# Bucket keys and a sort ramp read from PSUM, count columns sharing a bank, and a 512/270 split of the first sort, in a graph layer with routed experts

**Profiler page.** One profiled execution on the slowest core, in us unless ns is written; L12 is line 12 of the kernel. 1 busy time (PEld: TensorE's weight loads), 2 busy tenths in 40 slices (PEclk: granted clock), 3 DMA queues, 4 the chain that ended last, 5 costly groups with the idle time before them and its releaser, 6 DMA issues. The chain is left out here.

```text
span 2995.0 us, 61130 instructions
## 1 busy us (share of the span) xinstructions
PE 2501.6 (84%) x14573; PEld 1553.9 (52%) x14574; DVE 1777.3 (59%) x5446; ACT 1259.9 (42%) x1998; POOL 2125.4 (71%) x2083
## 2 busy tenths in 40 slices
PE   6899997669999998898858878888788888598995
PEld 2455553225545544454425555555555555377774
DVE  8877777775555555555446666666666766522221
ACT  7387771337667665666502112111112211144443
POOL 0377776776777777777777777777777776267775
PEclk9999999779999999999969999999999998699998
DMA  5011102344333333333344444444444443145543
GB/s 173 2 44 36 45 26 76 102 151 120 107 106 110 109 105 101 108 107 104 109 116 129 128 121 130 130 126 127 122 130 130 131 126 110 40 66 79 82 79 52
DMA packets 175616, 298.87 MB, mean 100 GB/s; under 512 B 49155, under 2 KB 120836, under 8 KB 175494
## 3 DMA queue, kind: packets, MB, share of 16 engines
q0 software_dynamic: 103936, 234.01, 30.1%
q10 hardware_dynamic: 49718, 41.41, 4.4%
q1 hardware_dynamic: 21840, 22.20, 2.3%
HBM read 255.56 MB, written 41.90 MB: 99 GB/s over the span
## 5 line engine op out<-in xcount | busy, mean ns | idle before, releaser
L447 POOL DMA_INDIRECT ring<-split_rows,live x782 | 793.9, 1015 | 265.3 <-issue 233.4
L447 POOL DMA_INDIRECT over<-split_rows,gather_row x782 | 771.3, 986 | 238.1 <-issue 231.4
L1678 PE MATMUL bank<-over,over 128*128 128x393 f16 x5248 | 905.7, 332 | 17.4 <-ACT over L621 13.7
L1678 PEld LDWEIGHTS bank<-over,over 128*128 128x128 f16 x5248 | 510.6, 98 | 389.3 <-ACT over L621 14.4
L621 ACT ACTIVATE over<-live,live 128x788 f16<-128x788 f16 x588 | 504.1, 938 | 252.2 <-PE bank L1678 182.0
L1754 PE MATMUL bank<-over,dense 128*128 x976 | 289.5, 399 | 150.3 <-SPq L535 75.2
L408 POOL DMA_INDIRECT list<-sort,sort x254 | 267.8, 1054 | 188.8 <-DVE sort L1006 106.3
L1754 PE MATMUL bank<-ring,dense 128*128 x976 | 290.2, 406 | 123.6 <-SPq L535 74.0
L1755 PE MATMUL bank<-ones_col,dense 128*128 128x1 f16 x1952 | 332.0, 170 | 0.0
L1022 DVE TENSOR_SCALAR over<-iota_cols,live,live 128x128 f32<-128x128 f16 x784 | 233.9, 351 | 140.1 <-PE bank L1678 140.1
L621 ACT ACTIVATE over<-live,sort 128x788 f16<-128x788 f16 x264 | 233.7, 942 | 79.9 <-PE bank L1678 73.6
(11 more groups left out here) (307 smaller groups left out, 3551.0 us busy)
## 6 DMA issues: line engine op xcount, KB each, us to landing
norm<-in_x SPq DMA_DIRECT2D x20, 640.0 KB
ring<-split_rows,live POOLq DMA_INDIRECT x782
over<-split_rows,gather_row POOLq DMA_INDIRECT x782, 2.7
split_rows<-over SPq DMA_DIRECT2D x10, 640.0 KB, 3.4
dense<-in_x ACTq DMA_DIRECT2D x50, 128.0 KB
dense<-in_edge_means ACTq DMA_DIRECT2D x50, 128.0 KB
out<-dense ACTq DMA_DIRECT2D x25, 256.0 KB, 2.5
routed_rows<-dense ACTq DMA_DIRECT2D x25, 256.0 KB
```

Source lines behind the costliest of these rows:

```text
L447: g.indirect_dma_start(out=rings[d][:, i % ring_slots[d], :], out_offset=None, in_=table[:], in_offset=bass.IndirectOffsetOnAxis(ap=gather ...
L1678: ins = t.matmul(bank[h][:, 0:HS + 1], rows_(half), slots(h), start=False, stop=False, skip_group_check=True)
```

**Starting point.**

| what | number |
|---|---|
| median of three runs | 2994.25 us (2994.16 to 2998.76) |
| profiled execution: its time, its span | 2996.77 us, 2995.0 us |
| busy over the span: PE, DVE, ACT, POOL | 2501.6, 1777.3, 1259.9, 2125.4 us |
| first sort, 300 to 350 us: PE, DVE, ACT, POOL busy | 50.00, 37.84, 39.80, 38.48 us of 50 |
| first pass of gathers, 900 to 1200 us: the same | 270.57, 170.11, 193.34, 230.01 us of 300 |
| second pass of gathers, 2000 to 2200 us: the same | 162.92, 132.55, 37.47, 152.77 us of 200 |

**Reference program.**

```python
xl = x @ W.T + b
msgs = xl[src]
agg = segment_sum(msgs, dst, num_segments=6250)
cnt = segment_sum(ones, dst, num_segments=6250)
mean = agg / maximum(cnt, 1.0)[:, None]
```

**Modification.**

- The first sort takes 512 tiles and the scatter 270, and `row_scales` comes after two turns of the sort instead of three.
- After those two turns VectorE copies the ramp `iota_cols` into a PSUM bank, and makes the first sort's later step columns from that copy. The words, and the second sort, still read `iota_cols` from SBUF.
- `node_key` leaves SBUF: the two keys lie in PSUM bank 7 in the first direction and in bank 5 in the second.
- The counts, which had banks 5 and 7, become columns 0 and 1 of bank 5, and in the second direction column 0 of bank 2, the bank of `n_bank`. So clearing a count waits until the column of the bucket before has been read (`inv_ready`), or until `n_bank` has been (`pre_new_ready`).

```diff
-SORTED_TILES = 528
+SORTED_TILES = 512
...
-FIRST_TURNS = 3
+FIRST_TURNS = 2
...
-        node_key = sb("node_key", [P, 2, P], F32)
...
-        sums, counts = (banks[4], banks[6]), (banks[5], banks[7])
+        sums = (banks[4], banks[6])
+        counts = ((banks[5][:, 0:1], banks[5][:, 1:2]), (banks[2][:, 0:1],))
+        node_keys = [bank[:, 0:2 * P].rearrange("p (a m) -> p a m", a=2) for bank in (banks[7], banks[5])]
+        iota_bank = banks[7].bitcast(F16)[:, 0:STEPS]
...
-            def sort_step(d, t, i, words, slots):
+            def sort_step(d, t, i, words, slots, iota):
...
-                    ins = e.tensor_scalar(slots, iota_cols[:], slot_of[d][:, bass.ds(t, 1)], 2.0,
+                    ins = e.tensor_scalar(slots, iota, slot_of[d][:, bass.ds(t, 1)], 2.0,
                                           ALU.is_le, ALU.mult)
...
-            first_groups(0, FIRST_TURNS)
+            first_groups(0, FIRST_TURNS, iota_cols[:])
             row_scales()
+            v.wait_ge(S["fold_done"], 2)
+            step(e.tensor_copy(banks[7][:, 0:STEPS // 2], iota_cols[:].bitcast(F32)))
             for s_ in range(LN_GROUPS):
-                first_groups(FIRST_TURNS + s_ * ROW_TURNS, FIRST_TURNS + (s_ + 1) * ROW_TURNS)
+                first_groups(FIRST_TURNS + s_ * ROW_TURNS, FIRST_TURNS + (s_ + 1) * ROW_TURNS, iota_bank)
                 low_rows(s_)
...
-                e.tensor_scalar(node_key[:, k, :], iota_cols[:, 0:P], bucket_key[:, bass.ds(j, 1)], None, ALU.add
+                e.tensor_scalar(node_keys[d][:, k, :], iota_cols[:, 0:P], bucket_key[:, bass.ds(j, 1)], None, ALU.add
                                 ).then_inc(S["key_ready"], 1)
...
-                        node_key[:, k:k + 1, :].to_broadcast([P, BATCH, P]),
+                        node_keys[d][:, k:k + 1, :].to_broadcast([P, BATCH, P]),
                         ALU.is_equal).then_inc(S["node_onehot_ready"], 1)
...
-                t.matmul(counts[k][:, 0:1], zeros16[:, 0:P], ones_col[:], start=True, stop=False,
+                if not (isinstance(j, int) and j == 0):
+                    pe.sem_inc(S["turn"], 1)
+                    pe.wait_ge(S["pre_new_ready" if d else "inv_ready"], j)
+                t.matmul(counts[d][k], zeros16[:, 0:P], ones_col[:], start=True, stop=False,
                          skip_group_check=True)
...
+            pe.wait_ge(S["decoded"], 4)
             for o in range(2):
                 turn_a(0, o)
                 bucket_sum(1, o)
```

More of the change, by code:

```diff
@@ L1035, in later_groups @@
                         sort_step(1, r * (sum(BURST) * TURN * GROUP) + (g * GROUP + i), i, row_word[:, buf, :],
-                                  slot_step[:, buf, :])
+                                  slot_step[:, buf, :], iota_cols[:])
             def decode_rows(d):
@@ L1087, in decode_receivers, with first_groups @@
                 v.wait_ge(S["decoded"], 2 * d + 2)
-            def first_groups(first, last):
+            def first_groups(first, last, iota):
                 with v.Fori(first, last) as r:
@@ L1095, in first_groups @@
                             k = g_ * GROUP + i
-                            sort_step(0, r * SORT_BUFS + k, i, row_word[:, k, :], slot_step[:, k, :])
-            first_groups(0, FIRST_TURNS)
+                            sort_step(0, r * SORT_BUFS + k, i, row_word[:, k, :], slot_step[:, k, :], iota)
+            first_groups(0, FIRST_TURNS, iota_cols[:])
             row_scales()
+            v.wait_ge(S["fold_done"], 2)
+            step(e.tensor_copy(banks[7][:, 0:STEPS // 2], iota_cols[:].bitcast(F32)))
             for s_ in range(LN_GROUPS):
-                first_groups(FIRST_TURNS + s_ * ROW_TURNS, FIRST_TURNS + (s_ + 1) * ROW_TURNS)
+                first_groups(FIRST_TURNS + s_ * ROW_TURNS, FIRST_TURNS + (s_ + 1) * ROW_TURNS, iota_bank)
                 low_rows(s_)
@@ L1140, in bucket_mean @@
                 v.wait_ge(S["bucket_done"], j + (d * BUCKETS + 1))
-                e.tensor_scalar(has_edge[:, bass.ds(j, 1)], counts[k][:, 0:1], 1.0, None, ALU.min)
-                e.tensor_scalar(inv_count[:, 0:1], counts[k][:, 0:1], 1.0, LO_SCALE, ALU.max, ALU.mult
+                e.tensor_scalar(has_edge[:, bass.ds(j, 1)], counts[0][k], 1.0, None, ALU.min)
+                e.tensor_scalar(inv_count[:, 0:1], counts[0][k], 1.0, LO_SCALE, ALU.max, ALU.mult
                                 ).then_inc(S["inv_step"], 1)
@@ L1241, in out_means @@
                 v.wait_ge(S["bucket_done"], j + (BUCKETS + 1))
-                e.tensor_scalar(inv_count[:, 0:1], counts[0][:, 0:1], 1.0, LO_SCALE, ALU.max, ALU.mult
+                e.tensor_scalar(inv_count[:, 0:1], counts[1][0], 1.0, LO_SCALE, ALU.max, ALU.mult
                                 ).then_inc(S["inv_step"], 1)
-                e.tensor_scalar(flags[:, 0:2, 1:2], counts[0][:, 0:1].rearrange("p (a o) -> p a o", o=1).to_broadcast([P, 2, 1]),
+                e.tensor_scalar(flags[:, 0:2, 1:2], counts[1][0].rearrange("p (a o) -> p a o", o=1).to_broadcast([P, 2, 1]),
                                 1.0, None, ALU.min)
@@ L1427, in next_key @@
             def next_key(j, k):
-                e.tensor_scalar(node_key[:, k, :], iota_cols[:, 0:P], bucket_key[:, bass.ds(j, 1)], None, ALU.add
+                e.tensor_scalar(node_keys[1][:, k, :], iota_cols[:, 0:P], bucket_key[:, bass.ds(j, 1)], None, ALU.add
                                 ).then_inc(S["key_ready"], 1)
@@ L1443, in visit @@
                                                                             ).to_broadcast([P, BATCH, P]),
-                        node_key[:, k:k + 1, :].to_broadcast([P, BATCH, P]),
+                        node_keys[1][:, k:k + 1, :].to_broadcast([P, BATCH, P]),
                         ALU.is_equal).then_inc(S["node_onehot_ready"], 1)
@@ L1754, in visit @@
                         summed = t.matmul(sums[k][:, :], oh, rows, start=False, stop=False, skip_group_check=True)
-                        ins = t.matmul(counts[k][:, 0:1], oh, ones_col[:], start=False, stop=False,
+                        ins = t.matmul(counts[d][k], oh, ones_col[:], start=False, stop=False,
                                        skip_group_check=True)
@@ L1766, in bucket_sum @@
                 visit(hi, False)
-                t.matmul(counts[k][:, 0:1], zeros16[:, 0:P], ones_col[:], start=False, stop=True,
+                t.matmul(counts[d][k], zeros16[:, 0:P], ones_col[:], start=False, stop=True,
                          skip_group_check=True).then_inc(S["bucket_done"], 1)
```

**After the run.** Change in run time: -1.4%.

The changed kernel takes 2954.32 us (median of four runs, 2945.02 to 2955.10) against 2994.2 us: a ratio of 0.9859, 95% interval 0.9845 to 0.9873, or about 40 us less. Its profiled execution took 2953.69 us and has a span of 2951.9 us, 43.1 less than before; the profiled execution of the kernel before was 2.6 us above its median.

A forecast was written before the change was run, and what follows sets the result against it. GpSimd's gathers were taken to pace both passes and TensorE to bound the first sort. The terms 7 + 32 + 18 - 5 = 52 us saved gave 2942 us, with a range of 2905 to 2980.

The forecast's parts named there:

- The first pass's term: First pass of gathers: keys in PSUM remove the comparisons' share, some two thirds of 51 us hold-up, saving about 32 us.
- The second pass's term: Second pass of gathers: keys in PSUM remove some two thirds of 28 us hold-up, saving about 18 us.
- The new waits: Waits on the counts, on TensorE: usually other work there; 5 us charged, including what TensorE doesn't follow in the first pass.
- The first sort's term: First sort, bound by TensorE: 16 tiles fewer while 270 stores keep up at 1.27 us each; 7 us saved.
- TensorE's part of the forecast: First sort: at 0.67 us a tile on TensorE, 16 tiles fewer save 10.7 us.
- The way to slower that was named: PSUM columns double from 0.47 us, VectorE paces the sort, stores add 22 us, gathers stay held: about 3012; slower 0.08.

**Why the prediction was right on the gathers and wrong on the first sort.**

**The main cause.** GpSimd's indirect gathers pace both passes, and in these runs a VectorE comparison with both inputs in SBUF held up a gather that began beside it: 1.39 us instead of 0.95. With the key in PSUM the comparison takes as long as before (688 and 694 ns), but the gathers under it take 0.94 to 0.95 us. The passes became 23.9 and 26.3 us shorter, and they are the whole of the kernel's gain. With the keys alone put back into SBUF the kernel took 3003.50 us and the passes 1049.9 and 1011.8 us (1046.5 and 1009.5 before the change), so the place of that one input is the cause. The Trainium skill says in "SBUF — State Buffer", section "Who interferes with whom", that a VectorE instruction with two SBUF inputs contends with a GpSimd instruction that reads SBUF, because its second input comes through the read interface that they share. Both traces agree that the second SBUF input is what costs, with the numbers above; the interface itself no run shows. The same section reports a probe in which `tensor_tensor` did not stall DMAs; these indirect ones it does lengthen, and here the measurement decides.

**The first pass's term.** The forecast was that the comparisons make up two thirds of the gathers' 51 us of hold-up, 32 us; the gathers lost 33.1 (793.9 to 760.8 us). But the pass became only 23.9 us shorter, since GpSimd now waits longer for ring slots that TensorE has to free. After, the waits of GpSimd were these (engine, tile, line <- releaser: us in total, times, longest):

```profile
POOL ring L449 <- PE bank L1761: 35.4, 39, 13.8
```

Before they were 19.0 us, 16.4 less, while the time of issue fell by 7.3 (233.4 to 226.1 us). For TensorE's not following and for the new waits 5 us were charged; in this pass it was 33.1 - 23.9 = 9.2. The new waits alone don't make it: with the keys back in SBUF and the waits kept, GpSimd waited 19.0 us as before. What holds TensorE back when the gathers are faster stays open.

**The second pass's term.** Forecast at 18 us, measured 26.3. The comparisons were taken to make up two thirds of the hold-up of 28 us; with the key in PSUM the mean fell from 986 to 953 ns, where 0.95 us is undisturbed, so they were nearly all of it.

**The new waits.** The prediction said that the waits added to TensorE before it clears a count would mostly cost nothing. That held in the second pass. TensorE's waits in 1540 to 2480 us of the profile after:

```profile
PE bank L1746 <- DVE dense L1284: 47.4, 45, 2.3
...
PE bank L1761 <- SPq L537: 8.0, 14, 0.7
```

TensorE now waits 47.4 us before clearing a count for VectorE to read `n_bank` (L1746), but its wait for gathered rows fell from 73.4 to 8.0 us: the one wait took the place of the other, and GpSimd waited 4.3 us for slots, where it had been 6.7. With the keys back in SBUF and the waits kept, the two waits were 41.6 and 32.9 us, together about the 73.4 of before.

**The first sort's term.** This step failed. The forecast was 7 us saved, because TensorE bounds the sort and the 270 stores would keep up at 1.27 us each, 342.9 us together. The sort did end earlier (its last step columns at 456.2 us instead of 464.4), but the stores took 1.325 us each, 357.7 us from 115.73 to 473.45, and with the list load behind them became what is waited for: VectorE stood 12.03 us for it. The first gather came 4.0 us later, 2.0 of which the first store already had at its start, for a reason that no run shows (with the whole first sort put back as before, the first gather was still 2.1 us later). TensorE's part of the forecast was about right: without that wait the first gather would have come near 469 us, 8 us earlier than before (an estimate, 481.0 less 12.0). For the stores the undisturbed pace was right (0.96 us and 0.30 of issue), but it was taken for the mean, which was 1.00 and 0.32. Stores are longer where VectorE still reads SBUF alone: up to 1.39 us in the first two turns, and 1.74 us beside the last layer-norm subtraction. And twice the issue of a store took 3.0 us, as it did before the change. With the old split of 528/254 put back the kernel took 2948.27 us, a ratio of 0.9833 to the kernel before (0.9817 to 0.9850), where the full change has 0.9859 (0.9845 to 0.9873) on another chip; with the whole first sort as before it took 2951.05 us. So this part of the change bought nothing measurable; some 2 us of the gathers' later start are its stores.

**The sum.** 52 us were forecast. In the profiles the terms are +4.0 - 23.9 - 26.3 + 3.1, which is 43.1 us less. Against the forecast the first sort came out 11.0 us worse, the two passes together 5.2 better (50.2 where 32 + 18 - 5 = 45 were forecast) and the end 3.1 worse, so that the total lies as near as it does is in part luck. The 3.1 us behind the last gather were not forecast and are not explained: with other parts of the first sort put back they were 0.6 to 2.6, with the keys back in SBUF -3.4. The way to slower that was named, to about 3012 us, was that a column from PSUM doubles and VectorE then paces the sort. It did not come true: a column went from 474 to 624 ns and the sort still ended earlier. Its 16 more stores at 1.38 us make 22 us, so 3016 us and not 3012 unless some slack is taken off. Two readings were loose, without harm to the forecast: the operation with one PSUM input beside which a gather took 0.95 us was a subtraction of the same size, not a comparison, and TensorE's idle share was a tenth in the first pass (270.57 us busy of 300) but nearly a fifth in the second (162.92 of 200).

**What to carry to other kernels.**

When GpSimd issues indirect DMAs back to back, look for the long ones in its timeline and at what VectorE runs beside them; here moving one of two SBUF inputs to PSUM cost VectorE nothing in an operation that kept its rate, and nearly all gathers beside it ran undisturbed. When two engines share a job, read the mean pace of the slower one over the whole job, with its disturbed stretches, before work is moved to it. A new wait on an engine that already waits for something else may only change the name of its wait.

**What the runs showed of the hardware.**

That in the second pass the hold-up nearly vanishes with one input in PSUM was not expected: some two thirds were forecast, and the gathers' mean fell to 953 ns. In the first pass it stayed at 973. A 16-bit `tensor_scalar` of 788 columns takes 474 ns on average with its ramp in SBUF and 624 ns with it in PSUM, in the same loop, while a two-input f32 comparison of 512 columns takes 694 ns with both in SBUF and 688 ns with one in PSUM. The Trainium skill says in "VectorE: DVE Perf Modes", section "Why PSUM operands drop a tier", that an operand in PSUM rules out the modes that use both SBUF read ports; the column's longer time and the comparison's unchanged one agree with it.
